# The state's matrix in two fp16 parts with a scale found on the chip, instead of three bf16 parts

## What was changed

A is scaled by a power of two, found on the chip from its largest magnitude, and split into two fp16 parts; before, it was scaled by 1/4096 and split into three bf16 parts. All four products of parts are taken: hi and lo each with two parts. The z of the steps is then in scaled units, so the part of z that is in PSUM before the steps is clamped by VectorE into SBUF (clamp_z) and copied back into PSUM with the scale by ScalarE (seed), once a tile, and tanh takes the inverse of the scale from a register. The scale is made at the start: VectorE takes the maximum of each partition, PE spreads it over all partitions, and VectorE makes the power of two, its inverse and the limits.

```diff
-A_PARTS = 3
+A_PARTS = 2
+A_TOP = 14
-        a_part = [sb(f"a_part{n}", [P, KB, DIM], BF16) for n in range(A_PARTS)]
+        a_part = [sb(f"a_part{n}", [P, KB, DIM], F16) for n in range(A_PARTS)]
@@ scalar
+            z_scale = act.alloc_register("z_scale")
+            def seed(tile):
+                if tile == (0, 0):
+                    act.wait_ge(z_inverse_done, 1)
+                    act.reg_load(z_scale, z_inverse[0:1, 0:1].bitcast(I32))
+                after(act, clamped, tile)
+                nc.scalar.activation(z_bank[tile[1] % 2][:, 0:DIM], z_clamped[:, :], ACT.Copy,
+                                     scale=z_unit[:, 0:1]).then_inc(seeded, 1)
...
-                        nc.scalar.activation(state[b][:, :, s, :], z[b][:, :, s, :],
-                                             ACT.Tanh).then_inc(state_done[s], 1)
+                        nc.scalar.activation(state[b][:, :, s, :], z[b][:, :, s, :], ACT.Tanh,
+                                             scale=z_scale).then_inc(state_done[s], 1)
...
                     if s == 6 and active(back_tile):
                         sigmoid(back_tile, 0, gu_step[1 - b])
+                    if s == 6 and active(front_tile):
+                        seed(front_tile)
@@ vector
+            def find_units():
+                dve.wait_ge(attn_w[3], 16)
+                nc.vector.tensor_reduce(a_max[:, :], a_sb[:, :, :].rearrange("p k n -> p (k n)"), AX.X, ALU.max,
+                                        apply_absolute_value=True).then_inc(a_max_done, 1)
+                dve.wait_ge(ident_done, 1)
+                dve.wait_ge(a_max_done, 1)
+                nc.vector.tensor_scalar(a_spread[:, :], ident[:, :], a_max[:, :], None,
+                                        ALU.mult).then_inc(a_spread_done, 1)
+            def make_units():
+                dve.wait_ge(a_shared, 1)
+                nc.vector.tensor_reduce(a_max[:, :], down_bank[:, 0:P], AX.X, ALU.max).then_inc(a_max_done, 1)
+                dve.wait_ge(a_max_done, 2)
+                nc.vector.tensor_scalar(a_top[:, :], a_max[:, :], 2.0 ** -40, 2.0 ** 100, ALU.max,
+                                        ALU.min).then_inc(a_top_done, 1)
...
+            def clamp_z(tile):
+                after(dve, ac_done, tile)
+                after(dve, seeded, tile, 1)
+                nc.vector.tensor_scalar(z_clamped[:, :], z_bank[tile[1] % 2][:, 0:DIM], z_above[:, :], z_below[:, :],
+                                        ALU.min, ALU.max).then_inc(clamped, 1)
             def split_a():
...
-                nc.vector.tensor_scalar(a_rest[0][:, :, :], a_sb[:, :, :], 1.0 / KEPT_UNIT, None,
+                dve.wait_ge(a_unit_done, 1)
+                nc.vector.tensor_scalar(a_rest[0][:, :, :], a_sb[:, :, :], a_unit[:, :], None,
                                         ALU.mult).then_inc(a_scaled, 1)
...
+                    if s == 6 and active(front_tile):
+                        clamp_z(front_tile)
                     if s == 6 and active(back_tile):
...
+                if isinstance(base, int) and off == FIRST_PHASE:
+                    find_units()
+                    make_units()
@@ tensor
+                        if s == 0:
+                            after(pe, seeded, now)
                         after(pe, hi_done[s], now)
                         step_products(now, s, kept_hi, A_PARTS)
                         after(pe, lo_done[s], now)
-                        step_products(now, s, kept_lo, A_PARTS - 1).then_inc(z_done[s], 1)
+                        step_products(now, s, kept_lo, A_PARTS).then_inc(z_done[s], 1)
...
             pe.wait_ge(ident_done, 1)
+            pe.wait_ge(a_spread_done, 1)
+            nc.tensor.matmul(down_bank[:, 0:P], ones[:, 0:P], a_spread[:, :], start=True, stop=True).then_inc(a_shared, 1)
             phases(pe, phase)
```

More of the change, by code:

```diff
@@ L40 @@
 F16 = mybir.dt.float16
+I32 = mybir.dt.int32
 ALU = mybir.AluOpType
@@ L57 @@
 KEPT_UNIT = 4096.0
-A_PARTS = 3
+A_PARTS = 2
+A_TOP = 14
+EXPONENT = 0x7F800000
+ONE_STEP = 1 << 23
 SILU_PARTS = ((0,), (1,), (2, 3))
@@ L105, in gated_recurrence_ffn @@
         bo_sb = sb("bo_sb", [P, DIM])
-        a_part = [sb(f"a_part{n}", [P, KB, DIM], BF16) for n in range(A_PARTS)]
+        a_part = [sb(f"a_part{n}", [P, KB, DIM], F16) for n in range(A_PARTS)]
+        a_max, a_top, a_power, a_unit, z_unit, z_inverse = (
+            sb(n, [P, 1]) for n in ("a_max", "a_top", "a_power", "a_unit", "z_unit", "z_inverse"))
+        a_spread = sb("a_spread", [P, P])
+        z_short, z_above, z_below = sb("z_short", [P, 1]), sb("z_above", [P, 1]), sb("z_below", [P, 1])
+        z_clamped = sb("z_clamped", [P, DIM])
         a_rest = [sb(f"a_rest{n}", [P, KB, DIM]) for n in range(A_PARTS)]
@@ L185, in gated_recurrence_ffn @@
         a_scaled, a_part_done, a_rest_done = sem("a_scaled"), sem("a_part_done"), sem("a_rest_done")
+        a_max_done, a_spread_done, a_shared, a_top_done, a_power_done, a_unit_done, z_unit_done, z_inverse_done = (
+            sem(n) for n in ("a_max_done", "a_spread_done", "a_shared", "a_top_done", "a_power_done", "a_unit_done",
+                             "z_unit_done", "z_inverse_done"))
+        z_limit_done, clamped, seeded = sem("z_limit_done"), sem("clamped"), sem("seeded")
         w_summed, w_totalled, w_joined, w_meaned, w_scaled, w_rounded, w_clamped, w_ready = (
@@ new lines, in make_units @@
+            def make_units():
[4 more added lines that the diff above has]
+                                        ALU.min).then_inc(a_top_done, 1)
+                dve.wait_ge(a_top_done, 1)
+                nc.vector.tensor_scalar(a_power[:, :].bitcast(I32), a_top[:, :].bitcast(I32), EXPONENT, None,
+                                        ALU.bitwise_and).then_inc(a_power_done, 1)
+                dve.wait_ge(a_power_done, 1)
+                nc.vector.tensor_scalar(a_unit[:, :].bitcast(I32), a_power[:, :].bitcast(I32), -1.0,
+                                        float((254 + A_TOP) * ONE_STEP), ALU.mult, ALU.add).then_inc(a_unit_done, 1)
+                dve.wait_ge(a_unit_done, 1)
+                nc.vector.tensor_scalar(z_unit[:, :], a_unit[:, :], KEPT_UNIT, None, ALU.mult).then_inc(z_unit_done, 1)
+                nc.vector.tensor_scalar(z_inverse[:, :], a_power[:, :], 2.0 ** -A_TOP / KEPT_UNIT, None,
+                                        ALU.mult).then_inc(z_inverse_done, 1)
+                dve.wait_ge(z_inverse_done, 1)
+                nc.vector.tensor_scalar(z_above[:, :], z_inverse[:, :], 2.0 ** 20, 2.0 ** 100, ALU.min,
+                                        ALU.mult).then_inc(z_limit_done, 1)
+                nc.vector.tensor_scalar(z_short[:, :], z_inverse[:, :], 2.0 ** 20, None, ALU.min).then_inc(z_limit_done, 1)
+                dve.wait_ge(z_limit_done, 2)
+                nc.vector.tensor_scalar(z_below[:, :], z_short[:, :], -2.0 ** 100, None,
+                                        ALU.mult).then_inc(z_limit_done, 1)
+                dve.wait_ge(z_limit_done, 3)
```

## The program it belongs to

```python
def step(carry, xs):                         # q = layernorm(x), k = v = ctx
    r, state = carry
    r = decay * r + kt * vt
    retained = qt * r
    inp = retained @ Wi.T + bi
    gate = sigmoid(inp @ Wg.T + bg)
    blended = gate * state + (1.0 - gate) * inp
    state = tanh(blended @ A.T + inp @ Bm.T)
    out = state @ Wo.T + bo
x = x + scan(step)
y = act_quant(layernorm(x))
x = x + act_quant(silu(y @ q(w_gate).T) * (y @ q(w_up).T)) @ q(w_down).T
```

## Baseline

| | |
|---|---|
| median of 3 runs | 463.06 us (461.25 to 463.54) |
| profiled execution, its own time | 463.07 us |
| its span in the trace | 461.1 us |
| granted TensorE clock, mean | 0.961 of full speed |
| PE busy | 416.4 us, 90% |
| PE weight loads busy | 366.4 us, 79% |
| VectorE (DVE) busy | 383.7 us, 83% |
| ScalarE (ACT) busy | 232.0 us, 50% |
| GpSimd (POOL) busy | 227.0 us, 49% |

### Profiler output for the unedited kernel

The page is one execution under the profiler, slowest core; times in us unless marked ns, Lnnn a source line. Parts: engine busy times, 40 slices in busy tenths (PEclk is TensorE's granted clock), DMA queues, the critical chain, the costliest instruction groups (busy, mean ns, idle before and its releaser), DMA issues. The chain is left out here.

```text
span 461.1 us, 18664 instructions
## 1 busy us (share of the span) xinstructions
PE 416.4 (90%) x7174; PEld 366.4 (79%) x7174; DVE 383.7 (83%) x1408; ACT 232.0 (50%) x628; POOL 227.0 (49%) x650
## 2 busy tenths in 40 slices
PE   1889999999999999999999999999999999999852
PEld 1778778888898888888888888888888888898531
DVE  4665988988998888898898888888898888887663
ACT  2555555555555455555455455555455455555432
POOL 2234555555545555555555555555545555544410
PEclk9956999999999999999999999999999999999787
DMA  7801101110111111111011111111011111000000
GB/s 216 321 2 37 36 4 47 48 49 15 36 47 49 48 49 47 48 50 32 26 41 49 49 48 48 47 41 49 22 37 48 49 47 50 24 26 26 14 11 23
DMA packets 20248, 22.56 MB, mean 49 GB/s; under 512 B 2624, under 2 KB 19136, under 8 KB 19776
## 3 DMA queue, kind: packets, MB, share of 16 engines
q1 hardware_dynamic: 19584, 20.33, 14.1%
q10 hardware_dynamic: 576, 1.05, 0.7%
HBM read 17.17 MB, written 4.19 MB: 46 GB/s over the span
## 5 line engine op out<-in xcount | busy, mean ns | idle before, releaser
L393 ACT ACTIVATE state<-z_bank 128x32 f32<-128x32 f32 x256 | 50.6, 198 | 191.4 <-PE z_bank L726 187.4
L726 PEld LDWEIGHTS z_bank<-kept_hi,a_part 128*128 128x128 bf16 x3072 | 110.4, 96 | 25.3 <-DVE kept_hi L515 13.5
L726 PE MATMUL z_bank<-kept_hi,a_part 128*128 128x16 f16 x3072 | 115.5, 170 | 4.9 <-DVE kept_hi L515 4.8
L250 POOL TENSOR_TENSOR kept<-state,scaled_gate 128x32 f32<-128x32 f32 x224 | 58.8, 263 | 110.7 <-ACT state L393 110.2
L726 PE MATMUL z_bank<-kept_lo,a_part 128*128 128x16 f16 x2048 | 89.9, 170 | 16.0 <-POOL kept_lo L254 15.9
L254 POOL TENSOR_TENSOR kept_lo<-kept,kept_hi 128x32 f16<-128x32 f32 x224 | 75.2, 336 | 43.2 <-DVE kept_hi L515 33.2
L726 PEld LDWEIGHTS z_bank<-kept_lo,a_part 128*128 128x128 bf16 x2048 | 69.4, 96 | 19.8 <-POOL kept_lo L254 18.9
L528 DVE SCALAR_TENSOR_TENSOR h<-g_bank,gu_step,sig 128x256 f32<-128x256 f32 (+1 forms) x96 | 54.5, 568 | 15.7 <-ACT sig L379 15.7
L515 DVE TENSOR_TENSOR kept_hi<-state,scaled_gate 128x32 f16<-128x32 f32 x256 | 48.0, 187 | 22.8 <-ACT state L393 21.7
L538 DVE TENSOR_TENSOR h<-h,u_bank 128x256 f32<-128x256 f32 x128 | 53.2, 417 | 11.6 <-PE u_bank L731 11.3
L379 ACT ACTIVATE sig<-g_bank,gu_step 128x512 f32<-128x512 f32 x64 | 44.0, 688 | 10.5 <-PE g_bank L731 10.5
(11 more groups left out here) (79 smaller groups left out, 750.5 us busy)
## 6 DMA issues: line engine op xcount, KB each, us to landing
x_in<-x SPq DMA_DIRECT2D x32, 128.0 KB, 2.2
ctx_in<-ctx_t SPq DMA_DIRECT2D x32, 128.0 KB, 2.3
x_res<-x SPq DMA_DIRECT2D x32, 128.0 KB, 2.3
out<-x_out SPq DMA_DIRECT2D x32, 128.0 KB, 1.7
w_f<-w_gate SPq DMA_DIRECT2D x1, 1024.0 KB, 5.1
w_f<-w_up SPq DMA_DIRECT2D x1, 1024.0 KB, 7.1
w_f<-w_down SPq DMA_DIRECT2D x1, 1024.0 KB, 9.1
wg_sb<-wg ACTq DMA_DIRECT2D x1, 256.0 KB, 3.3
```

The lines of the kernel that those rows point to most:

```text
L250: ops.tensor_tensor(kept[:, :, :], state_before(eng, tile, s), scaled_gate[tile[1] % 2][:, :, s, :], ALU.mult).then_inc(kept_done[s], 1)
L393: nc.scalar.activation(state[b][:, :, s, :], z[b][:, :, s, :], ACT.Tanh).then_inc(state_done[s], 1)
L726: last = nc.tensor.matmul(z[tile[1] % 2][:, n, s, :], a_part[part][:, k, n * P:(n + 1) * P], kept_part[:, k, :], start=False, stop=True, s ...
```

## Expected

Recurrence through products, tanh and kept_hi, with VectorE's in-order list setting kept_hi in a tile's second half; 463.1 - 3.4 (tiles) + 4.2 (start), near 464 us, range 454 to 476.

## Measured

Change in run time: +1.5%.

The changed kernel takes 469.33 us in the median of 4 runs (468.92 to 471.14), beside 463.15 us in the median of 4 runs for the kernel before (461.25 to 463.54). The ratio of the mean times is 1.015 (the two medians alone give 1.013), with a 95% interval of 1.0128 to 1.0172: slower by about 7 us. The profiled execution was the slowest of the four, 471.14 us with a span of 469.1 us, so its span is 8.0 us longer than the one before, of which the median shows 6 to 7.

What follows compares the result with a forecast made beforehand.

Steps and rivals of the forecast that it cites:

- gain in the tiles: Steady tiles: 0.29 us saved by fewer products less 0.18 us for the clamp, net 0.11 us a tile, 3.4 us in 31 tiles.
- Four products fewer save 0.29 us a tile: Recurrence from step 7 to x2: four of twenty products a step removed, 0.10 us a step, about 0.29 us a tile.
- The strongest rival: First half of a tile: VectorE's waits shrink too, saving 0.3 to 0.4 us a tile, about 456 us; faster had 0.31.
- The clamp takes 0.42 us and about 0.1 us of waiting: VectorE ahead of step 7's kept_hi: x_out delayed 0.5 us, 0.34 us idle absorbs most, cost 0.18 us a tile.
- ScalarE's copy, which was to have room: ScalarE's list: the new copy into PSUM has room; no cost was given for it.
- The start costs 3.2 us for the scale and 1 us for the first clamp, 4.2 in all: Before the first kept_hi: finding the scale ahead of the first ret 3.2 us, the waiting clamp another 1 us.
- A tanh that slows with its scale in a register gives over 470 us: ScalarE's tanh: slower with its scale in a register, over 470 us; no chance of its own was given.

## Review

### Why the prediction was right in its direction and low in its size

The change made the kernel slower by 1.5% (469.33 for 463.15 us), and the main cause is a wait of VectorE in each tile. The new clamp stands in VectorE's list right behind kept_hi of step 6, the seventh of a tile's eight steps, and waits there for the products of cand, the last that go into what it clamps. VectorE is idle for 0.28 us, and all that is behind it in the list, up to kept_hi of step 7, comes later by 0.37 us. With that wait alone taken away, the clamp and its work left in place, the kernel took 459.22 us (ratio to the kernel before 0.9937, interval 0.9916 to 0.9957, beside 1.015 with the wait: some 10 us) and a tile 12.61 us for 12.98. The second cause is the chain that finds the scale at the start, about 2.8 us: with the scale as constants the kernel took 467.73 us (ratio 1.009). Without the wait the change would have been a gain, as the four products fewer are worth 7 us (456.16 us with them alone).

The forecast was near 464 us, slower likeliest, 454 to 476. It had the change lose at the start (4.2 us) and gain in the tiles (3.4 us). The start did cost that much, but the tiles lost too, so the direction came out right with the sign of the tiles wrong: in part that was luck. Its steps:

- *Four products fewer save 0.29 us a tile, where PE or the state sets the pace.* Right in kind and a little high. Alone they took a tile from 12.86 to 12.64 us, 0.22, of the 0.8 us that PE saves. The strongest rival, 0.3 to 0.4 us a tile saved since VectorE's waits shrink too, did not come either.
- *The clamp takes 0.42 us and about 0.1 us of waiting, of which the 0.34 us idle before kept_hi of step 7 absorbs most, so 0.18 us.* This is the step that failed, and in it the wait: 0.37 us for 0.1. The work came out near enough. Counted from start to start, since an operation of VectorE starts before the one ahead of it has ended (the clamp at 216.29, kept_hi from 216.19 for 0.19 us), the clamp holds the list for 0.46 us (216.29 to 216.75 in the kernel without the wait), and the slack was 0.44: before the change x_out began at 216.11, the next operation can start 0.37 us after x_out starts (222.32 to 222.69 in the changed kernel), and kept_hi of step 7 began only at 216.92. So the work is absorbed but for 0.02 us, and the wait comes on top in full: 2.22 us from kept_hi of step 6 to that of step 7, for 1.83. The net was a loss of 0.13 us a tile (12.98 for 12.85) instead of a gain of 0.11.
- The wait could have been read from the kernel before. In its timeline the products of cand end at 215.52, and VectorE's next operation behind kept_hi of step 6 began at 215.19, when nothing yet waited for them:

```profile
214.41 1.11 PE L717 MATMUL z_bank<-cand,a_sb 128*128 128x128 f32 x8
...
215.09 0.19 DVE L515 TENSOR_TENSOR kept_hi<-state,scaled_gate 128x32 f16<-128x32 f32 x1
```

That is 0.33 us, close to the 0.37 that was measured. In the changed kernel these products begin no earlier against kept_hi of step 6: 0.68 us ahead of it (219.79 and 220.47), as before (214.41 and 215.09).

- *What was left out: the clamp moves the scan.* Before, the scan ran beside kept_lo of step 6, which took 0.81 us; in the changed kernel the scan comes later and kept_lo takes 0.25. That is not why the clamp's work was free: with the clamp put behind the scan kept_lo took 0.81 us again, and kept_hi of step 7 came 1.85 us after that of step 6 all the same. But it shows when the whole clamp is taken out, work and wait: that gave back only 0.28 us a tile (460.20 us), less than taking the wait alone. The state of step 6 is late again, ScalarE's work behind it too, and *ScalarE's copy, which was to have room*, then delays the tanh of step 7 by some 0.06 us: 1.46 us from kept_hi of step 7 to the next one, for 1.37 with the clamp in place and no wait.
- *The start costs 3.2 us for the scale and 1 us for the first clamp, 4.2 in all.* Right: the first ret came 3.59 us later (13.02 for 9.43) and the first kept_hi 4.64 (23.64 for 19.00). With the scale as constants it came 4.1 us earlier, but the kernel gained only some 2.8 us: in the profiled run tile 2 then took 13.92 us for 12.55, its granted TensorE clock partly at the lower level.
- *A tanh that slows with its scale in a register gives over 470 us.* It didn't: tanh takes 198 ns before and after.

So the sum went wrong in the tiles. In the profiled executions the whole recurrence took 3.02 us longer where the forecast had it 3.4 us shorter: 3.46 more in tiles 3 to 30 and 0.26 in the last, 0.70 less in the first three. With 0.44 us more at the start than forecast and 0.34 at the end, the forecast's 0.8 us becomes the 8.0 us by which the span grew.

### What to carry to other kernels

An operation added to a list that works in order costs what it waits for as much as what it does: before placing it, read from the old timeline when its input is ready and when the list gets there, and look for a place behind work that needs no wait (behind the scan, the clamp gave back 0.24 of the 0.37 us, since other work moved with it). Idle time further down the same list can absorb such an addition only once, so work and wait must be added up, both from start to start, before the slack is taken off. And a part of a change that pays (here the fewer products, 7 us) should be timed alone, since the whole can hide it.

### What the runs showed of the hardware that was not expected

- GpSimd's two-input operations were held while the scan on VectorE ran beside them. In the kernel before, kept_lo took 0.81 us from 215.42, beside the scan from 215.44 to 216.19. In the changed kernel it takes 0.25 us, and the scan, from 221.65 to 222.40, falls on the next operation of GpSimd (kept, from 221.79), which takes 0.66 us for 0.25. In the kernel whose clamp doesn't wait, the scan, from 217.00 to 217.75, falls on rstd, which takes 1.10 us instead of 0.55:

```profile
216.99 1.10 POOL L333 TENSOR_TENSOR rstd<-var,minus_half 128x1 f32<-128x1 f32 x1
```

The Trainium skill, "SBUF — State Buffer", section "Who interferes with whom", states that a VectorE instruction with two SBUF inputs contends with a GpSimd instruction that reads SBUF, and calls the ports that the two engines share an exclusive lock. These rows agree: kept_lo and kept end within 0.05 us of the scan's end, rstd 0.34 us behind it.

- A clamp of 128x256 out of PSUM with two limits from SBUF takes 0.54 us; the addition of the same size with one PSUM input, the row that its price was taken from, takes 0.42 us. What makes the difference was not tried.
- Weight loads of fp16 parts take as long as those of bf16 parts, 96 to 97 ns a load.
- In the first 60 us the granted clock differed between the profiled executions. With the scale as constants it was 0.69 of full speed between 52 and 56 us, a mix of its two levels, 2.4 and 1.2 GHz; PE had been busy for 2.82 of the 4 us ahead of that. In the changed kernel it stayed at 1.00 between 48 and 60 us, though PE was busy for only 2.75 us between 52 and 56. Why it fell in one and not in the other was not settled, nor whether it is the kernel or the execution, since each kernel has one trace.
